# Edge coefficients per chunk instead of per step, and the message products in one instruction

**Profile.** How to read it: one execution, slowest core, us unless ns; L and a number is a source line. 1 busy time by engine, 2 the same in 40 slices (tenths; PEclk the granted TensorE clock), 3 DMA queues, 4 the chain that set the end, 5 groups by cost and what they waited for, 6 DMA issues and landing times. The chain is left out here.

```text
span 6923.1 us, 135353 instructions
## 1 busy us (share of the span) xinstructions
PE 4514.0 (65%) x26486; PEld 3369.9 (49%) x26486; DVE 5943.6 (86%) x16784; ACT 3872.1 (56%) x13083; POOL 4701.3 (68%) x4814
## 2 busy tenths in 40 slices
PE   4666667777777666666767777732565666666667
PEld 3455555566666545555655666631233333333336
DVE  4677788899999867778888999977889999999996
ACT  5333334444444223333444444447888999999995
POOL 2577777777777157777777777724777777777660
PEclk7788999999999878899999999977999999999999
DMA  5433333333333343333333333333222222222212
GB/s 203 142 101 101 103 102 102 103 104 104 104 104 104 93 130 101 102 103 103 103 103 102 103 105 104 104 97 105 59 60 61 59 61 61 60 61 61 56 49 77
DMA packets 311528, 650.82 MB, mean 94 GB/s; under 512 B 94408, under 2 KB 169687, under 8 KB 309450
## 3 DMA queue, kind: packets, MB, share of 16 engines
q0 software_dynamic: 217104, 581.09, 29.6%
q1 hardware_dynamic: 82394, 48.94, 2.4%
q10 hardware_dynamic: 11232, 12.47, 0.7%
HBM read 571.58 MB, written 70.59 MB: 93 GB/s over the span
## 5 line engine op out<-in xcount | busy, mean ns | idle before, releaser
L823 POOL DMA_INDIRECT e_kv<-kv,e_idx x3126 | 3098.4, 991 | 966.5 <-issue 913.0
L1456 PE MATMUL m_agg<-m_vals,m_oh 128*128 128x352 f32 x3708 | 1255.0, 475 | 965.0 <-DVE m_vals L1512 962.2
L823 POOL DMA_INDIRECT m_hv<-h_planar,m_idx x1563 | 1474.8, 944 | 519.2 <-issue 453.3
L985 PE MATMUL e_agg<-e_vals,e_ohf 128*128 128x136 f32 x7488 | 1260.4, 308 | 457.6 <-DVE e_vals L1140 412.6
L1456 PEld LDWEIGHTS m_agg<-m_vals,m_oh 128*128 128x128 f32 x3708 | 659.0, 191 | 1560.6 <-issue 1076.1
L1063 ACT ACTIVATE e_qw<-e_q_ps 128x12 f32<-128x12 f32 x1248 | 239.6, 192 | 2102.3 <-DVE e_prod L1123 2090.6
L985 PEld LDWEIGHTS e_agg<-e_vals,e_ohf 128*128 128x128 f32 x7488 | 1033.1, 204 | 639.9 <-ACT e_vals L1052 396.3
L975 PE MATMUL e_q_ps<-qtab,e_ohT 128*128 x7488 | 1167.4, 297 | 26.3 <-ACT e_ohT L1038 25.6
L1123 DVE TENSOR_TENSOR e_prod<-e_kv,e_q_ps 128x384 f32<-128x384 f32 x1248 | 680.7, 545 | 457.1 <-SPq L794 397.0
L975 PEld LDWEIGHTS e_q_ps<-qtab,e_ohT 128*128 128x128 f32 x7488 | 1048.0, 208 | 42.2 <-issue 40.4
L1495 DVE TENSOR_TENSOR m_prod<-m_hv,m_co_ps 128x384 f32<-128x384 f32 x1854 | 922.1, 555 | 118.0 <-SPq L794 65.3
(11 more groups left out here) (181 smaller groups left out, 5796.1 us busy)
## 6 DMA issues: line engine op xcount, KB each, us to landing
e_kv<-kv,e_idx POOLq DMA_INDIRECT x3126
kv<-n_kvs POOLq DMA_DIRECT2D x28, 896.0 KB, 4.9
m_hv<-h_planar,m_idx POOLq DMA_INDIRECT x1563
n_xin<-x_p SPq DMA_DIRECT2D x28, 448.0 KB, 4.2
skip<-n_kvs POOLq DMA_DIRECT2D x28, 448.0 KB, 5.5
n_sin<-skip SPq DMA_DIRECT2D x28, 448.0 KB, 4.9
slot_coef<-o_co SPq DMA_DIRECT2D x5, 2496.0 KB, 7.7
m_co<-slot_coef ACTq DMA_DIRECT2D x78, 156.0 KB
```

The lines of the kernel that those rows point to most:

```text
L823: pool.indirect_dma_start(out=ring[:, s, :], out_offset=None, in_=table, in_offset=bass.IndirectOffsetOnAxis(ap=idx[:, q * RING * C + s:q ...
L985: last = pe.matmul(agg[:, ch % 2, 0:OW], ohf[:, ch % 2, r, :], vals[:, ch % 2, r, :], start=(r == 0), stop=(r == C - 1))
L1456: last = pe.matmul(agg[:, ch % 2, 0:MW], oh[:, ch % 2, r, :], vals[:, ch % 2, r, :], start=(r == 0), stop=(r == C - 1))
```

**Timings so far.**

- median of 3 runs: 6927.66 us (6924.04 to 6929.2)
- profiled execution, its own time: 6924.79 us
- its span in the trace: 6923.1 us
- busy, share of the span: PE 65%, VectorE 86%, ScalarE 56%, GpSimd 68%
- last copy of coefficients in the tables' stage: 91.4 us
- gathers of the two attention passes: from 252.2 to 4528.9 us, 942/946/1508 ns (min/median/max)
- gathers of the message pass (1,563): from 4750.6 to 6736.0 us, 938/944/1009 ns
- products of the message pass: from 4768.4 to 6799.9 us
- small ScalarE copies of the message pass (L1438): 1,854, 451.0 us busy
- VectorE busy from 5400 to 6000 us: 577.46 of 600 us
- ScalarE busy from 5400 to 6000 us: 564.53 of 600 us

**Computes.**

```python
h = jnp.maximum(_layernorm(x, axis=-1), 0.0)
x = x + _L0_gnn_ref(h, edge_weight, ...)      # two transformer convolutions over the edges, 4 heads of 32
h = jnp.maximum(_layernorm(x, axis=-1), 0.0)
x = x + _L1_gnn_ref(h, edge_index, edge_attr_9, w0, w1, w2, w3, w4)

# _L1_gnn_ref
summand = _tensor_product(x[i], edge_attr, [w0, w1, w2, w3, w4])   # i = src
out = jax.ops.segment_sum(summand, j, num_segments=x.shape[0])     # j = dst
return out / float(np.sqrt(NUM_NEIGHBORS))
```

**Modification.** Coefficients are made once per chunk. Attributes come in a new layout (`attr_p`, by chunk) and are loaded by ScalarE's queue in attention pass 0, one group of 24 columns of 128 edges at a time; 11 of the 13 coefficients, and a term of the other two, are made there by ScalarE, two by VectorE, and the group is stored. The gather and transposition of the attributes in the tables' stage are gone, and so are the coefficient copies there. In the message pass SyncE loads the coefficients of each chunk into a ring of 16 slots in SBUF and announces a chunk once both its rows and its coefficients are there. The products are one VectorE instruction with both inputs and the output in SBUF; the scalar part of all three columns is made by VectorE, where ScalarE made the third one. The step records are packed in two tables instead of three, and VectorE reads the record of the next step ahead.

```diff
 # attention pass 0, ScalarE
+            def attributes(g):
+                if g < GC:
+                    act.dma_start(attr[:, g % 2, :, :], env["attr_p"][:, g, :, :]).then_inc(S["attr"][g % 2], 16)
+            def coefficients(g, ch):
+                if ch == 0:
+                    act.wait_ge(S["attr"][g % 2], 16 * (g // 2 + 1))
+                    if g >= 2:
+                        act.wait_ge(S["cst"][g % 2], 16 * (g // 2))
+                    for d, (_, _, (a, w)) in enumerate(double):
+                        act.activation(second[:, d, :], attr[:, g % 2, a, :], ACT.Copy, scale=w).then_inc(S["c2"], 1)
+                for col, a, w in single[2 * ch:2 * ch + 2]:
+                    act.activation(coef[:, g % 2, :, col], attr[:, g % 2, a, :], ACT.Copy, scale=w).then_inc(S["c1"], 1)
+                if ch == NCH - 1:
...
+                    act.dma_start(env["coef_d"][:, g * T:(g + 1) * T, :], coef[:, g % 2, :, :]).then_inc(S["cst"][g % 2], 16)
+                    attributes(g + 2)
 # attention pass 0, VectorE, once in a group
+            def two_terms(g):
+                dve.wait_ge(S["c2"], len(double) * (g + 1))
+                for d, (col, (a, w), _) in enumerate(double):
+                    dve.scalar_tensor_tensor(out=coef[:, g % 2, :, col], in0=attr[:, g % 2, a, :], scalar=w, in1=second[:, d, :],
+                                             op0=ALU.mult, op1=ALU.add).then_inc(S["cd"], 1)
 # message pass, SyncE
+            def fetch(sp, t):
+                j = t % RING
+                sp.dma_start(co[:, j * C:(j + 1) * C, :], env["coef_d"][:, t * C:(t + 1) * C, :]).then_inc(cl[t % 4], 16)
 # in relay, for each chunk
+            if fetch:
+                sp.wait_ge(coef_in[j % 4], 16 * (((2 * m + q) * RING + j) // 4 + 1))
 # message pass, buffers
-        co = sb("co", [P, 2, T, NCOEF])
+        co = sb("co", [P, RING * C, NCOEF])
-        prod0 = sb("prod0", [P, 2, C, 4, MUL])
-        prod12 = c.enter_context(nc.psum_tensor("m_prod12", [P, 4, 512], F32))
-        co_ps = c.enter_context(nc.psum_tensor("m_co_ps", [P, 2, 512], F32))
+        prod = sb("prod", [P, 2, C, 4, 3, MUL])
 # message pass, ScalarE
-                    for k in range(3):
-                        act.activation(vals[:, ch % 2, C - 1, D + k * MUL:D + (k + 1) * MUL], hv[:, bass.ds(first + (C - 1), 1), 0:MUL],
-                                       ACT.Copy, scale=co[:, q, s, 9 + k:10 + k])
 # message pass, VectorE
-                    for i in range(3):
-                        p = prod0[:, ch % 2, :, :, :] if i == 0 else \
-                            prod12[:, 2 * (ch % 2) + i - 1, 0:C * D].rearrange("p (r k u) -> p r k u", r=C, k=4)
-                        dve.tensor_tensor(p, hv[:, here, MUL + i * MUL:MUL + (i + 1) * MUL].unsqueeze(2)
-                                          .to_broadcast((P, C, 4, MUL)),
-                                          cp[:, q, s0:s0 + C, i:12:3].unsqueeze(3).to_broadcast((P, C, 4, MUL)),
-                                          ALU.mult).then_inc(pr, 1)
+                    by_vector = hv[:, here, MUL:4 * MUL].unsqueeze(2).to_broadcast((P, C, 4, 3 * MUL))\
+                        .rearrange("p r k (i u) -> p r k i u", i=3)
+                    by_coef = co[:, here, 0:12].rearrange("p r (k i) -> p r k i", i=3).unsqueeze(4)\
+                        .to_broadcast((P, C, 4, 3, MUL))
+                    dve.tensor_tensor(prod[:, ch % 2, :, :, :, :], by_vector, by_coef, ALU.mult).then_inc(pr, 1)
-                    dve.tensor_tensor(vals[:, ch % 2, 0:C - 1, D:D + 96].rearrange("p r (k u) -> p r k u", k=3),
+                    dve.tensor_tensor(vals[:, ch % 2, :, D:D + 96].rearrange("p r (k u) -> p r k u", k=3),
...
+                    upcoming = record(dve, mybir.EngineType.DVE, *((m, q, ch + 1) if ch + 1 < NCH else
+                                                                   (m, 1, 0) if q == 0 else (m + 1, 0, 0)))
+                    out = vals[:, ch % 2, :, D + 96:MW].rearrange("p r (k u) -> p r k u", k=4)
+                    flat = lambda i: prod[:, ch % 2, :, :, i, :]
-                    dve.tensor_tensor(out, prod0[:, ch % 2, :, :, :].rearrange("p r k u -> p r (k u)"), flat(0), ALU.add).then_inc(p01, 1)
+                    dve.tensor_tensor(out, flat(0), flat(1), ALU.add).then_inc(p01, 1)
                     if before:
                         add_sums(*before, col)
                     dve.wait_ge(p01, done(m, q, NCH, ch + 1))
-                    dve.tensor_tensor(out, out, flat(1), ALU.add).then_inc(rd, 1)
+                    dve.tensor_tensor(out, out, flat(2), ALU.add).then_inc(rd, 1)
```

More of the change, by code:

```diff
@@ L76, in ring_groups, with coef_groups @@
     return ceil_div(nt, RING)
+def coef_groups(nt):
+    return ceil_div(nt * C, T)
 def slot_uses(nt, j):
@@ L129, in wigner_112, with build @@
     return r / np.linalg.norm(r)
-def build(nc, x_p, src_p, dst_t, dlast, ew_t, attr_t, weights, out):
+def build(nc, x_p, src_p, dst_t, dlast, ew_t, attr_p, weights, out):
     n_rows = x_p.shape[0]
@@ L137, in build @@
     SP = NBLK * P * C
-    assert NT + NBE <= MASK and n_rows == NBE * P and dst_t.shape[0] == NT + 1 and G >= 6 and NBE >= 4 and NT >= 6 * RING
+    assert NT + NBE <= MASK and n_rows == NBE * P and dst_t.shape[0] == NT + 1 and G >= max(6, coef_groups(NT) + 2) and NBE >= 4 and NT >= 6 * RING
     def scratch(name, shape, dt):
         return nc.dram_tensor(name, shape, dt, kind="Internal").ap()
-    coef_d = scratch("slot_coef", (P, SP, NCOEF), F32)
+    coef_d = scratch("chunk_coef", (P, coef_groups(NT) * T, NCOEF), F32)
     rec_d = scratch("step_records", (REC, NBLK, P), F32)
+    mrec_d = scratch("message_records", (1, NBLK * P), I32)
     kv_d = [scratch(f"kv{l}", (NBE * P, 2 * D), F32) for l in range(2)]
@@ L158, in build @@
         wr = top.enter_context(nc.sbuf_tensor("wr", [P, SP], F32))
-        rec = top.enter_context(nc.sbuf_tensor("rec", [1, REC, NBLK * P], I32))
+        rec = top.enter_context(nc.sbuf_tensor("rec", [1, NBLK * P], I32))
         lastr = top.enter_context(nc.sbuf_tensor("lastr", [1, NT], I32))
@@ L188, in step_tables @@
     dlr, wr, rec, lastr = env["dlr"], env["wr"], env["rec"], env["lastr"]
[L189 to L192, removed]
     R = C * P
@@ L221, in step_tables @@
         rows_w = sb("rows_w", [P, 2, R])
-        rows_a = sb("rows_a", [P, 2, 9 * R])
         rows_df = sb("rows_df", [P, R])
         rows_dl = sb("rows_dl", [P, R])
-        o_at = sb("o_at", [P, 9, P, C])
-        second = sb("second", [P, N_TWO, R])
-        o_co = sb("o_co", [P, 2, P * C, NCOEF])
+        mrec = sb("mrec", [1, NBLK * P], I32)
         ps = [c.enter_context(nc.psum_tensor(f"pt{i}", [P, 4, P], F32)) for i in range(3)]
-        pa = [c.enter_context(nc.psum_tensor(f"pa{i}", [P, 4, P], F32)) for i in range(4)]
+        pw = [c.enter_context(nc.psum_tensor(f"pw{i}", [P, 4, P], F32)) for i in range(3)]
         consts = sem("pre_consts"); consts0 = sem("pre_consts0"); dl_in = sem("pre_last"); cd = sem("pre_calc")
@@ L234, in step_tables @@
         rf = sem("pre_rowsf"); tr = sem("pre_tr"); ev = sem("pre_ev")
-        atc = sem("pre_attr"); coz = sem("pre_coef"); tw = sem("pre_two")
-        st = [sem(f"pre_store{q}") for q in range(2)]
+        mst = sem("pre_store"); ew = sem("pre_w")
         block = c.enter_context(nc.Block())
@@ L239, in step_tables @@
         B_READY = 18 + NBLK
[L242 to L246, removed]
         @block.gpsimd
@@ L260, in _ @@
                     pool.wait_ge(tr, C * (k - 1))
-                for buf, tab in ((rows_d, "dst_t"), (rows_w, "ew_t"), (rows_a, "attr_t")):
+                for buf, tab in ((rows_d, "dst_t"), (rows_w, "ew_t")):
                     pool.indirect_dma_start(out=buf[:, k % 2, :], out_offset=None, in_=env[tab],
@@ L276, in _ @@
                     .then_inc(bin_, 16)
[L277 to L283, removed]
+            sp.wait_ge(rp, 1)
+            sp.dma_start(env["mrec_d"], mrec[:, :]).then_inc(mst, 16)
+            sp.wait_ge(mst, 16)
         @block.tensor
@@ L297, in _ @@
                     if n >= C:
-                        pe.wait_ge(ev, 2 * (n - C + 1))
-                    if n >= 2:
-                        pe.wait_ge(atc, 3 * (n - 1))
+                        pe.wait_ge(ev, n - C + 1)
+                        pe.wait_ge(ew, n - C + 1)
                     e = slice(r * P, (r + 1) * P)
                     pe.transpose(ps[r][:, 1, :], rows_dl[:, e], ident[:, :])
[L303 to L307, removed]
+                    pe.transpose(pw[r][:, 0, :], rows_w[:, q, e], ident[:, :]).then_inc(tr, 1)
         @block.scalar
@@ L312, in _ @@
                 k, r = n // C, n % C
+                here = slice(k * R, (k + 1) * R)
                 act.wait_ge(tr, n + 1)
[L314 to L325, removed]
+                act.activation(wr[:, here].rearrange("p (n r) -> p n r", r=C)[:, :, r], pw[r][:, 0, :], ACT.Copy).then_inc(ew, 1)
         @block.vector
@@ L368, in _ @@
```

(126 more changed lines are left out.)

12 lines of the change are left out of this document (3 added, 9 removed).

**Estimate beforehand.** In the message pass GpSimd's gathers and VectorE were taken as nearly full. 6,928 + 290 (message pass) - 60 (tables) + 15 (first attention pass) = about 7,175 us; stated 7,180, range 7,050 to 7,340.

**Outcome.** The kernel now needs 2.0% more time.

The kernel after takes 7061.9 us (median of 4 runs, 7059.19 to 7073.28), the kernel before 6925.85 us: a ratio of 1.0201, 95% interval 1.0186 to 1.0216. It became slower by about 136 us. The profiled execution of after, with a span of 7071.1 us, is the longest of its four.

What follows compares the result with a forecast made beforehand.

Steps and rivals of the forecast that it cites:

- The cause: Message pass: VectorE instructions with two SBUF inputs after the change hold up GpSimd's gathers, 1.49 us each instead of 1.25.
- the size of the mean wait: Message pass: a gather arriving at a random moment of VectorE's step waits 0.24 us; 1,563 gathers take about 2,330 us.
- engines in step with each other: Message pass: synchronised phases can make the +290 us into +180 or +420.
- the next boundary: First attention pass: a held gather gets in when the comparison ends, though another operation with both inputs in SBUF follows.
- VectorE's lag: Message pass: VectorE's lag behind the last gather falls from 65 us to 15.
- The message pass: The pass grows from 2,053 us to 2,345, or +290 us.
- The tables' stage: Tables at the start: 55 copies of 874 ns and 30 of 846 ns leave ScalarE, about 60 us less.
- The first attention pass: It gains 13 small ScalarE operations per group, mostly in idle time, and two on VectorE: +15 us.
- ScalarE's 451 us of small copies: Message pass: these copies leave ScalarE, an engine that isn't the limit; no term in the sum.
- The rival: Message pass: f32 operands don't block gathers; pass 1,965 us, kernel about 6,795; chance of faster 0.13.

**Why the prediction held in its direction and was too high in its size.**

The change was forecast to cost 250 us, 7,180 us in all, and cost 136 us, 7061.9 us.

**The cause was right.** In the message pass, VectorE's product, the scalar part and both additions read two operands from SBUF after the change, where before one of the two lay in PSUM. A gather that starts while such an instruction runs is held up: in the kernel after, where the product is one instruction, it ends 0.82 us after the product does, instead of 0.94 us after its own start. One that is under way when the product starts is not. GpSimd issued gathers almost without a pause already (0.30 us between them), so each wait is time lost. Their mean went from 944 to 1123 ns, over 1,563 gathers 280 us. With the coefficients alone read from PSUM again, and all else as after the change, the kernel took 6851.9 us, 210 us less; with the coefficients alone moved to SBUF in the old kernel, 7014.2 us, 86 us more. This is the main cause of the measured outcome. The Trainium skill, "SBUF — State Buffer", section "Who interferes with whom", says that a VectorE instruction with two SBUF inputs contends with a GpSimd instruction that reads SBUF; the traces agree, with f32 operands too (mean 944, 1123, and 944 ns again when the operands were moved).

**The step that failed is the size of the mean wait.** It was taken as 0.24 us, for a gather that starts at a random moment of VectorE's step. It measured 0.18 us (1123 less 944 ns). The gathers aren't random: one that waits for the product's end is released there, ends 0.82 us later, and after a pause of 0.30 us the next one starts, 1.12 us behind the product's end. That is during the one addition that reads PSUM, where nothing holds it. In 1,400 us, 383 of 983 gathers started in that addition and waited for nothing, 381 started in the product and waited 0.45 us each, and 217 started while VectorE stood idle. The scalar part and the two additions, which made up 0.05 of the 0.24 us, held up none of them. The product's own share was 0.19 us and came out at 0.18, but not by random arrival: more gathers started in it than the sum has (39% against 32%), and each waited less (0.45 us against 0.6), which is luck. So 1,563 gathers took 2,231 us, not 2,330. The forecast had allowed for engines in step with each other, at +180 or +420 us for the pass; the pass came out at the lower of the two.

That a gather gets in at the next boundary between two such instructions, as the forecast read in the attention pass, held for the product in one instruction. With the product in three it did not: 78 of 963 gathers were held past it, and the kernel took 7140.5 us.

**VectorE's lag** behind the last gather was forecast to fall from 65 us to 15; it fell to 5 us. GpSimd's idle time between gathers fell by 35 us, from 519 to 484, as its waits for a free slot went from 58 us to 7; the forecast had that in it, with no such wait left. Together these gave back 94 of the 281 us. The message pass, forecast at +290 us, grew by 187 us.

**The tables' stage** was forecast to be 60 us shorter, as 85 ScalarE copies leave it; it was 61.1 us shorter. ScalarE was busy 64 of the 110 us before the node phase, and 6 of 48 after. But the gather and transposition of the attributes and VectorE's part of the coefficients left the same stage, and no run took the copies out alone: that the figures agree so closely may be luck.

**The first attention pass** was forecast to cost 15 us. From its first gather to that of the message pass the trace shows 21.4 us more, but the same code, in the old kernel with only the message pass edited, differed there by 13.6 us between two executions (4498.4 and 4512.0). The three other kernels that make the coefficients there took 4503.0, 4508.9 and 4511.7 us. The cost is small and not settled.

**ScalarE's 451 us of small copies** were said to leave an engine that isn't the limit. They left it (busy 565 of 600 us from 5400 us on before, 392 after), and in the kernel after nothing of that shows in the time. VectorE's work per step did get shorter (one product of 1356 ns for three in 1.49 us), but it only turned into waiting: 229 us idle ahead of the product in 1,400 us, after 76.

**The rival**, that f32 operands wouldn't block the gathers and the kernel would take 6,795 us, falls. What it hoped for is nearly what the kernel does once the operands are apart: 6851.9 us with one product instruction, 6845.8 with three. Its message pass of 1,965 us was not reached: they took 2030.3 and 2021.3 us.

The other explanation, that SyncE's load of coefficients for every chunk delays the chunk, falls as well: these loads, 521 of 19.5 KB, are in both kernels that were faster than before.

**What to carry to other kernels.**

Where GpSimd issues indirect gathers back to back, look at where VectorE's operands lie, not only at how long its instructions are: an instruction with two SBUF inputs that is 9% shorter (1.36 us for 1.49) can cost more than it saves, and a copy of 39 numbers to PSUM by an engine with time to spare (196 ns a step) won back 210 us. Such a cost is read from the spread of the gathers' durations (median 947, maximum 2093 ns), as the median shows nothing. And where two periodic engines block each other, an average over random arrivals is a guess of the order only: with one product instruction a gather waited 0.18 us for 0.24 by that sum, with three 0.21 for 0.13.

**What the runs showed of the hardware that was not expected.**

A gather isn't always let in at the boundary between two VectorE instructions that have two SBUF inputs. With the product in one instruction all the gathers that started in it were released at its end. With the product in three, from 5000 to 6400 us, 68 gathers that started 0.29 to 0.31 us into the first one waited 1.9 us, to the end of the fifth such instruction, and 10 that started 0.24 to 0.25 us into the second waited 1.5 us, to the same end. But 28 others that started in the first one at the same 0.29 to 0.31 us got in between two products, with 0.1 us of waiting. So the moment of the start doesn't tell the two apart; what does is open.

TensorE's mean granted clock was lower as the gathers slowed: between 5400 and 6000 us it was 1.00 before (2.4 GHz throughout), and 0.90 after, with fewer matmuls in that time (1,116 and 979), and 1.00 again with the coefficients and two products in PSUM. In the kernel after it fell to 1.2 GHz 21 times in these 600 us, for 3.4 or 6.8 us each. Between two of these falls, from 5599 to 5606 us, TensorE ran its six matmuls of a step in 2.0 us after 1.0 to 2.1 us of waiting. The windows view of the kernel after (window; us; busy us and count of PE, PEld, DVE, ACT, POOL; PEclk; DMA share; GB/s):

```profile
5400.00:6000.00 600.00, 374.47 (x979) 191.86 (x978) 499.64 (x815) 391.71 (x1160) 472.35 (x419) 0.90 0.22 52
```

The mean matmul of the sums took 523 ns from 5000 to 6400 us, before 475. Little of VectorE's time hung on it: of the 229 us that VectorE stood idle ahead of the product TensorE ended 11.5, while TensorE itself waited 526.8 us for VectorE's last addition.
